# The row of largest scores one group later in layer 0, and another order of work at the start of the program

**Profiler page.** One profiled execution on the slowest core, in us unless ns is written; L12 is line 12 of the kernel. 1 busy time (PEld: TensorE's weight loads), 2 busy tenths in 40 slices (PEclk: granted clock), 3 DMA queues, 4 the chain that ended last, 5 costly groups with the idle time before them and its releaser, 6 DMA issues.

```text
span 2978.4 us, 69056 instructions
## 1 busy us (share of the span) xinstructions
PE 2666.8 (90%) x29020; PEld 1562.5 (52%) x29020; DVE 2062.7 (69%) x3769; ACT 2051.0 (69%) x2427; POOL 1726.2 (58%) x1181
## 2 busy tenths in 40 slices
PE   6899988999889998899988999889988999889995
PEld 3455644556446564465635656356553555536562
DVE  6775767767676667767777587675776758767574
ACT  6676856868568586685766866577666687668683
POOL 5364764747547375573755746457464665647463
PEclk8899999999999999999999999899999999999997
DMA  3000001000100001000010000100002000010000
GB/s 120 23 2 2 2 12 54 2 1 2 34 32 2 1 2 43 23 2 1 2 43 23 2 1 2 44 23 2 1 2 65 2 2 1 1 44 2 2 2 22
DMA packets 32756, 48.15 MB, mean 16 GB/s; under 512 B 5152, under 2 KB 32032, under 8 KB 32448
## 3 DMA queue, kind: packets, MB, share of 16 engines
q1 hardware_dynamic: 30944, 43.13, 4.4%
q10 hardware_dynamic: 1504, 0.61, 0.1%
HBM read 30.95 MB, written 12.58 MB: 15 GB/s over the span
## 4 chain that ended last, share of the span: by engine, by line
PE 45%; POOL 17%; DVE 16%; issue 11%; ACT 10%; DMA 0%; POOLq 0%; ACTq 0%; SPq 0%; DVEq 0%
POOL pl L994 16%; PE ps L547 10%; PE ps L881 7%; PE ps L671 5%; PE ps L842 4%; PE ps L851 4%; PE ps L806 4%; PE ps L844 3%; DVE mxp L950 3%; ACT qa L655 2%; DVE stats L1110 2%; DVE x L1106 2%; ACT p L926 2%; PE ps L1085 2%; ACT ph L912 2%
## 5 line engine op out<-in xcount | busy, mean ns | idle before, releaser
L994 POOL TENSOR_TENSOR pl<-p,ph 128x1024 f16<-128x1024 f32 (+2 forms) x672 | 1088.3, 1632 | 426.1 <-ACT ph L912 418.2
L950 DVE TENSOR_REDUCE mxp<-ps 128x1 f32<-128x512 f32 (+2 forms) x1344 | 778.5, 625 | 258.4 <-PE ps L806 253.0
L926 ACT ACTIVATE p<-ps 128x1024 f32<-128x1024 f32 (+1 forms) x672 | 640.5, 953 | 170.4 <-PE ps L851 169.1
L912 ACT ACTIVATE ph<-p 128x1024 f16<-128x1024 f32 (+1 forms) x672 | 669.3, 996 | 21.4
L881 PEld LDWEIGHTS ps<-v,ph 128*128 128x128 f16 x9600 | 506.2, 97 | 130.9 <-issue 29.9
L881 PE MATMUL ps<-v,ph 128*128 128x65 f16 (+1 forms) x9600 | 531.0, 194 | 18.7 <-POOL pl L994 18.7
L881 PE MATMUL ps<-v,pl 128*128 128x65 f16 x4800 | 509.0, 192 | 0.0
L881 PEld LDWEIGHTS ps<-v,pl 128*128 128x128 f16 x4800 | 446.7, 99 | 0.0
L994 DVE TENSOR_TENSOR pl<-p,ph 128x512 f16<-128x512 f32 (+1 forms) x336 | 284.2, 846 | 183.8 <-ACT ph L912 182.5
L851 PE MATMUL ps<-qc,kc 65*128 65x512 f16 (+3 forms) x1344 | 381.8, 365 | 0.0
L686 POOL TENSOR_TENSOR v<-o,v 128x384 f16<-128x384 f32 x128 | 113.3, 890 | 442.1 <-ACT o L682 442.1
(11 more groups left out here) (188 smaller groups left out, 5152.9 us busy)
## 6 DMA issues: line engine op xcount, KB each, us to landing
xin<-in_x SPq DMA_DIRECT2D x8, 1536.0 KB, 7.0
x<-in_x SPq DMA_DIRECT2D x8, 1536.0 KB, 7.1
out<-x SPq DMA_DIRECT2D x16, 768.0 KB, 3.6
qc<-rowt SPq DMA_DIRECT2D x96, 2.0 KB
o<-in_L_conv_qkv_w SPq DMA_DIRECT2D x2, 576.0 KB, 9.3
p<-in_L_conv_qkv_w SPq DMA_DIRECT2D x1, 576.0 KB, 10.8
x<-in_L_attn_Wq SPq DMA_DIRECT2D x1, 576.0 KB, 11.8
x<-in_L_attn_Wk SPq DMA_DIRECT2D x1, 576.0 KB, 12.5
```

Of the source, the lines that this page charges most:

```text
L912: self.nc.scalar.activation(m.ph[:, i % RING, :, 0:w], m.p32[:, i % RING, :, 0:w], ACT.Copy).then_inc(self.s["hi"], 1)
L926: nc.scalar.activation(m.p32[:, i % RING, :, 0:w], m.ps[:, 2 * (i % 2):2 * (i % 2) + 2, 0:w], ACT.Exp, scale=SCALE).then_inc(s["exp"], 1)
L950: nc.vector.reduce_max(m.mxp[:, h % 2, kh, qt:qt + 1], m.ps[:, bank, 0:w], AX.X).then_inc(s["free"], 1)
L994: engine.tensor_tensor(m.pl[:, i % RING, part, 0:w], m.p32[:, i % RING, part, 0:w], m.ph[:, i % RING, part, 0:w], ALU.subtract).then_inc(s ...
```

**Old kernel.**

| | before |
|---|---|
| time, median of 3 | 2991.14 us |
| the profiled execution | 2980.41 us, span 2978.4 us |
| PE busy | 2666.8 us (90%) |
| DVE busy | 2062.7 us (69%) |
| ACT busy | 2051.0 us (69%) |
| POOL busy | 1726.2 us (58%) |
| mean granted TensorE clock | 0.968 |
| chain that ended last | PE 45%, POOL 17%, DVE 16%, issue 11%, ACT 10% |

**Computes.**

```python
# layer 0, on x normalised in groups of 12 channels
q, k, v = split(gn(x) @ qkv_w + qkv_b)                    # 6 heads of 64
attn = (q * SCALE) @ k.T + rel_h(q, Rh) + rel_w(q, Rw)    # 1024 x 1024 per head
x = x + (softmax(attn) @ v) @ proj_w + proj_b
# layer 1, on tokens
t = x + causal_attention(ln(x), Wq, Wk, Wv) @ Wo + bo
x = t + gelu(ln(t) @ kron(c_fc_1, c_fc_2).T) @ kron(c_proj_1, c_proj_2).T
```

**Modification.** In layer 0 the row moves from step `end` to `end + 1`; in layer 1 it stays. In the prologue, x is loaded first; the FFN transpositions go behind those of x and behind the position tables; normalised units have a buffer each; the turned copy of Q is read by ScalarE from PSUM, with the bias, in place of from the high part in SBUF; the weight parts of layer 1 and of the output projections go behind all pairs; the fourth pair has banks 0 and 1 of its own. In image 0 the position terms are made beside value tiles 2 to 5 in place of 0 to 3.

```diff
-        self.stage = [m.o[:, 0:3, :], m.o[:, 3:6, :],
-                      m.p32[:, 0:2, :, :].rearrange("p a b c -> p (a b c)")[:, 0:3 * C].rearrange("p (a b) -> p a b", a=3),
-                      m.x[:, 0:3, :], m.x[:, 3:6, :]]
+        held = m.p32[:, :, :, :].rearrange("p a b c -> p (a b c)")[:, 0:9 * C].rearrange("p (n a b) -> p n a b", n=3, a=3)
+        self.stage = [held[:, 0], held[:, 1], held[:, 2], m.x[:, 0:3, :], m.x[:, 3:6, :]]
...
         sp.sem_inc(self.stored, STORES)
+        sp.dma_start(self.m.xin[:, :, :], d.x_tiles[0]).then_inc(s["first_in"], 16)
+        sp.dma_start(self.cpin, d.c_proj_1).then_inc(s["ffn_in"], 16)
         sp.dma_start(self.c1in, d.c_fc_1.rearrange("(i p) a -> p i a", p=P)).then_inc(s["ffn_in"], 16)
-        sp.dma_start(self.cpin, d.c_proj_1).then_inc(s["ffn_in"], 16)
-        sp.dma_start(self.m.xin[:, :, :], d.x_tiles[0]).then_inc(s["first_in"], 16)
-        for i, r in enumerate((d.rel_h, d.rel_h, d.rel_w, d.rel_w)):
-            sp.dma_start(self.rel2[:, i, :], r).then_inc(s["rel_in"], 16)
         for i, (src, _, _) in enumerate(self.pieces):
             if i >= self.NS:
                 sp.wait_ge(s["lo_done"], i - self.NS + 1)
             sp.dma_start(self.stage[i % self.NS], src).then_inc(self.loads[i % self.NS], 16)
+            if i == NC_ - 1:
+                for j, r in enumerate((d.rel_h, d.rel_h, d.rel_w, d.rel_w)):
+                    sp.dma_start(self.rel2[:, j, :], r).then_inc(s["rel_in"], 16)
...
-        act.wait_ge(s["cp_mm"], NF)
-        nc.scalar.activation(m.cp[:, :, :], m.ps[:, 4, 0:NF * FA].rearrange("p (a b) -> p a b", a=NF), ACT.Copy).then_inc(s["cp_out"], 1)
-        act.wait_ge(s["c1_mm"], NF)
-        for r in range(2):
-            nc.scalar.activation(m.c1[r * FA:(r + 1) * FA, :], m.ps[0:FA, 1:4, :].rearrange("p a b -> p (a b)"), ACT.Copy).then_inc(s["c1_hi"], 1)
-
         for n in range(2 * NC_):
             act.wait_ge(norm.s["transposed"], norm.s.at("transposed", n + 1))
             norm.copy(act, n, n)
+        act.wait_ge(s["cp_mm"], NF)
+        nc.scalar.activation(m.cp[:, :, :], m.ps[:, 7, 0:NF * FA].rearrange("p (a b) -> p a b", a=NF), ACT.Copy).then_inc(s["cp_out"], 1)
         for i in range(self.NS):
             self.weight_high(act, i)
         for n in range(2 * NC_):
             norm.high(act, n)
+        act.wait_ge(s["c1_mm"], NF)
+        for r in range(2):
+            nc.scalar.activation(m.c1[r * FA:(r + 1) * FA, :], m.ps[0:FA, 1:4, :].rearrange("p a b -> p (a b)"), ACT.Copy).then_inc(s["c1_hi"], 1)
         act.wait_ge(s["biases_in"], 16 * 6)
         for i in range(2 * NPAIR):
-            if self.NS + i < len(self.pieces):
-                self.weight_high(act, self.NS + i)
-            qkv.pair_high(act, i)
-            if i < NPAIR:
-                for parity in range(2):
-                    act.wait_ge(qkv.s["hi"], qkv.s.at("hi", 2 * i + parity + 1))
-                    dst, src = qkv.turned(0, i, parity)
-                    nc.scalar.activation(dst, src, ACT.Copy).then_inc(qkv.s["turned_hi"], 1)
-        act.wait_ge(s["lo_done"], len(self.pieces))
+            for parity in range(2):
+                qkv.pair_high(act, i, (parity,))
+                if i < NPAIR:
+                    dst, _ = qkv.turned(0, i, parity)
+                    rows = own(parity)
+                    nc.scalar.activation(dst, qkv.out2(i)[rows, :].rearrange("p (h w) -> p w h", w=IMG), ACT.Identity,
+                                         bias=m.bqk[rows, i:i + 1]).then_inc(qkv.s["turned_hi"], 1)
+        for i in range(self.NS, len(self.pieces)):
+            self.weight_high(act, i)
...
             norm.normalise_dve(dve, n)
-            if n % 2 == 1:
-                norm.low_dve(dve, n)
+            if n == 3:
+                norm.low_dve(dve, 1)
+        norm.low_dve(dve, 3)
+        norm.low_dve(dve, 5)
...
+        dve.wait_ge(s["c1_hi"], 2)
+        nc.vector.tensor_tensor(m.c1[2 * FA:3 * FA, :], m.ps[0:FA, 1:4, :].rearrange("p a b -> p (a b)"), m.c1[0:FA, :], ALU.subtract).then_inc(s["c1_lo"], 1)
         dve.wait_ge(s["biases_in"], 16 * 6)
+        dve.wait_ge(s["bv_made"], 1)
+        nc.vector.tensor_copy(m.bv16[0:1, :], m.bv[0:1, :])
+        nc.vector.tensor_copy(m.bv16[IMG:IMG + 1, :], m.bv[IMG:IMG + 1, :]).then_inc(s["bias_hi"], 1)
+        dve.wait_ge(s["bias_hi"], 1)
+        nc.vector.tensor_tensor(m.bv16[IMG:IMG + 1, :], m.bv[IMG:IMG + 1, :], m.bv16[IMG:IMG + 1, :], ALU.subtract).then_inc(s["bias_lo"], 1)
-            if 4 + i < len(self.pieces):
-                self.weight_low(dve, 4 + i)
-            qkv.pair_low(dve, i)
-
+            for parity in range(2):
+                if i < NPAIR:
+                    dve.wait_ge(qkv.s["turned_hi"], 2 * i + parity + 1)
+                qkv.pair_low(dve, i, (parity,))
         dve.wait_ge(s["ka_made"], 1)
         for h in (0, 1):
             for p in (1, 2):
                 nc.vector.tensor_copy(m.ka0[other(h), slot(h) + p, :], m.ka0[other(h), slot(h), :])
-        nc.vector.reduce_sum(m.f2sum[:, :], m.cf2[:, :], AX.X)
-        dve.wait_ge(s["bv_made"], 1)
-        nc.vector.tensor_copy(m.bv16[0:1, :], m.bv[0:1, :])
-        nc.vector.tensor_copy(m.bv16[IMG:IMG + 1, :], m.bv[IMG:IMG + 1, :]).then_inc(s["bias_hi"], 1)
-        dve.wait_ge(s["bias_hi"], 1)
-        nc.vector.tensor_tensor(m.bv16[IMG:IMG + 1, :], m.bv[IMG:IMG + 1, :], m.bv16[IMG:IMG + 1, :], ALU.subtract).then_inc(s["const_dve"], 1)
+        nc.vector.reduce_sum(m.f2sum[:, :], m.cf2[:, :], AX.X).then_inc(s["const_dve"], 1)
+        for i in range(4, len(self.pieces)):
+            self.weight_low(dve, i)
...
+        pe.wait_ge(s["first_in"], 16)
+        for n in range(2 * NC_):
+            norm.transposes(pe, n, n).then_inc(norm.s["transposed"], 1)
...
+            if i == 2:
+                pe.wait_ge(s["c1_lo"], 1)
+            if i >= 4:
+                pe.wait_ge(qkv.s["turned_hi"], 2 * (i - 2))
             qkv.pair_products(pe, i, channel_ready=norm.ready if i == 0 else None)
-        pe.wait_ge(s["lo_done"], len(self.pieces))
+        pe.wait_ge(s["bias_lo"], 1)
         pe.wait_ge(s["made"], 1)
-        pe.wait_ge(s["const_dve"], 1)
+
+    def ready(self, pe):
+        pe.wait_ge(self.s["lo_done"], len(self.pieces))
+        pe.wait_ge(self.s["const_dve"], 1)
...
+    def held(self, n):
+        return (self.m.hT, self.m.lT)[n % 2][:, NC_ - 1, :].bitcast(F32)
...
+    def held(self, n):
+        return (self.m.hT, self.m.lT)[n % 2][:, n // 2, :].bitcast(F32)
...
-            steps[end].append(("row", h))
+            steps[end if self.causal else end + 1].append(("row", h))
...
+            if b == 0:
+                w.qkv0.bank, w.qkv0.before = (6, 4, 2, 0, 4, 2), (0, 0, 0, 0, 4, 6)
+            w.with_v = ((0,), (1,), (2,), (3,), (), (), (), ()) if b else ((), (), (0,), (1,), (2,), (3,), (), ())
...
+                if t == 5 and not before:
+                    prologue.ready(pe)
```

More of the change, by code:

```diff
@@ L143, in __init__ @@
         self.c1in = m.pl[:, 0, :, :].rearrange("p a b -> p (a b)").bitcast(F32)[:, 0:NF * FA].rearrange("p (a b) -> p a b", a=NF)
-        self.cpin = m.p32[0:FA, 2:4, :, :].rearrange("p a b c -> p (a b c)")[:, 0:FF]
+        self.cpin = m.o[0:FA, 0:4, :].rearrange("p a b -> p (a b)")
         self.relf = m.pl[:, 1, :, :].rearrange("p a b -> p (a b)").bitcast(F32)[:, 0:2 * NREL].rearrange("p (a b) -> p a b", a=2)
@@ L148, in __init__ @@
         names = ("ffn_in", "first_in", "rel_in", "biases_in", "hi_done", "lo_done", "ident_made", "group_made", "anti_made", "bv_made", "ka_made", "made",
-                 "filled", "zeroed", "cp_mm", "cp_out", "c1_mm", "c1_hi", "c1_lo", "rel_mm", "rel_out", "rel_hi", "bias_hi", "const_dve")
+                 "filled", "zeroed", "cp_mm", "cp_out", "c1_mm", "c1_hi", "c1_lo", "rel_mm", "rel_out", "rel_hi", "bias_hi", "bias_lo", "const_dve")
         self.s = {n: ctx.enter_context(nc.semaphore(f"const_{n}")) for n in names}
@@ L214, in vector @@
         nc.vector.memset(m.kc[0:1, NPAIR:NH, :], MSCALE)
-        dve.wait_ge(s["c1_hi"], 2)
-        nc.vector.tensor_tensor(m.c1[2 * FA:3 * FA, :], m.ps[0:FA, 1:4, :].rearrange("p a b -> p (a b)"), m.c1[0:FA, :], ALU.subtract).then_inc(s["c1_lo"], 1)
         for n in range(2 * NC_):
@@ L324, in tensor @@
         pe.wait_ge(s["ident_made"], 1)
+        pe.wait_ge(s["first_in"], 16)
+        for n in range(2 * NC_):
+            norm.transposes(pe, n, n).then_inc(norm.s["transposed"], 1)
         pe.wait_ge(s["ffn_in"], 32)
         for i in range(NF):
[L327 to L338, removed]
+            nc.tensor.transpose(m.ps[:, 7, i * FA:(i + 1) * FA], self.cpin[:, i * P:(i + 1) * P], m.ident[0:FA, 0:FA]).then_inc(s["cp_mm"], 1)
         pe.wait_ge(s["group_made"], NC_)
         norm.means(pe, 6).then_inc(norm.s["mean_mm"], 1)
+        pe.wait_ge(s["cp_out"], 1)
         norm.variances(pe, 7).then_inc(norm.s["var_mm"], 1)
@@ L346, in tensor @@
```

(20 more changed lines are left out.)

**Estimate beforehand.** TensorE was taken to set the pace of the groups (about 2.5 us each), so removed waits are mostly won. 2991 - 22 (row) - 18 (start) = 2951 us, between 2936 and 2972.

**Outcome.** The kernel now needs 1.0% less time.

The changed kernel took 2952.53 us (median of 6 runs, 2950.46 to 2967.59), the kernel before on the same chips 2989.05 us (median of 6, 2973.71 to 2993.95): a ratio of 0.990, with a 95% interval of 0.9877 to 0.9923, that is about 30 us (23 to 37); the two medians lie 36.5 us apart. The two profiled executions lie 27.6 us apart (spans of 2978.4 and 2950.8 us).

What follows compares the result with a forecast made beforehand.

Steps and rivals of the forecast that it cites:

- the bank that VectorE frees only after the maxima are combined: Layer 0, transposition of a head's maxima: TensorE waits for this bank, 28.2 us in 38 cases, nearly all in layer 0.
- The row's term: Layer 0, row one group later, when the vector engine has caught up: 22 of 28.2 us of waits won.
- the rest comes back as small waits: Layer 0 row waits: of 28.2 us, what remains beyond the 22 us counted as gain returns as small waits.
- The start: The 83 us before the program's first layer-0 softmax, run once: new order saves 18 us in all.
- the normalisation: Program start: with x loaded first and FFN work later, it begins 7 us sooner than 31.4 us.
- the shorter normalisation: Program start: with no shared buffers, the normalisation is about 2 us shorter.
- The Q and K pairs: Program start: ScalarE loses 1.16 us of weight part per Q pair, PSUM copies may get cheaper; 3 to 7 us over three pairs.
- The weight parts behind the pairs: Program start: with the fourth pair's free bank some 5 us more, but 5.4 us of DVE now precedes the first position terms.
- The other side: Layer 0: row's DMA has about 3.4 us; if 4.5 needed, 40 heads lose 44 us, time about 2995; slower: 0.03.

**Why the prediction was right, and which of its terms were too large.**

**The main cause.** Two independent gains. The row of largest scores one group later in layer 0 makes the kernel faster by about 15.5 us when it is changed alone (ratio 0.9948, 0.9932 to 0.9965), and the new order at the start of the program by about 13 us alone (0.9957, 0.9942 to 0.9973); in the traces the whole change has its first scores 11.5 us sooner and its eight layers 0 shorter by 13.7 us, of 27.6 us between the two spans. What the row's place saved is idle time of TensorE: 98.9 us in the eight layers 0 before, 85.6 us after, at the same busy time (1462.2 and 1461.8 us).

**Why the row waited, and why a later place helped.** The prediction put the wait down to the bank that VectorE frees only after the maxima are combined. For heads 1 and 4 of an image that was right (1.3 and 0.5 us each). What it didn't say is why VectorE was late: in head 1 an operation on 8 columns, 0.17 us when undisturbed, took 1.60 us, held until GpSimd's subtraction of 2.13 us ended. In head 2, with the longest wait (1.52 us), the combining operation was not held; VectorE's own subtraction behind it was, 2.63 us in place of 0.68, beside one of 2.15 us on GpSimd. With the combination made by a reduction, which stayed at 0.17 us, the scaling behind it took 1.40 us and the row still waited 1.10 us in place of 1.30. The Trainium skill, "SBUF — State Buffer", section "Who interferes with whom", says that a VectorE instruction with two SBUF inputs contends with a GpSimd instruction that reads SBUF, that one in a two-port mode, which `tensor_scalar` can enter, contends with GpSimd as well, that whichever begins first holds the other up until it has ended, and that `tensor_reduce` on trn2 never contends. The traces agree: up to 1.61 us for the combination with two inputs, up to 1.41 us for the scaling (its mode is not in the trace), and 0.170 to 0.172 us for the reduction. In head 1 the row a group later finds VectorE through with it: the operation is still held there, 1.60 us, but no longer in front of a wait of TensorE.

**The row's term, forecast as 22 us of 28.2 us of waits, was too large.** It measured 13.7 us in the trace and about 15.5 us when changed alone. 24.5 of the 28.2 us lay in layer 0 and all of them went. The step that failed is "the rest comes back as small waits": more than half of what went came back. Per image 3.3 us of the row's waits went and a 1.4 us wait of the output transposition. Back came 1.4 us of wait for the exponentials and 1.1 us more at a normalisation unit's transposition: the row had stood right in front of that unit in head 2, and the unit took over the same wait of 1.5 us. With smaller ones that leaves about 2 us per image in the seven images that prepare a next one. Moving this unit away too did not help: the next maxima then waited 1.98 us at that place, since VectorE is held there whatever stands next. In this kernel the wait behind the held engine was not moved away by moving the one that waits; it went only where the later place had slack.

**The clock, which the prediction left out.** With the row at its old place, TensorE's granted clock fell for a few microseconds behind an idle time of 1.97 us ahead of the row of head 3, in 4 of 7 images before and in 7 of 7 with only the start changed, for 1.6 us each: 6.5 and 11 us. With the row one group later it fell there in 1 of 14 images of the changed kernel and of the one with the row alone; but with the normalisation unit moved as well it fell in 6 of 7, with the same idle time. So the runs show where the clock fell, and not what decides it, and the row's place alone does not. Such dips make single executions differ by several microseconds. In the two profiled executions of before and after nothing of them is left as a gain: TensorE was busy for the same time.

**The start, forecast as 18 us, measured 11.5.** Executions with the same start differ by up to 1.8 us in their first scores (111.0 to 112.8 with the old one, 101.3 to 102.6 with the new one), so some 10 us is the better figure from the traces, beside the 13 us of the start alone. Its parts were not run one by one; what follows is read from the traces. The step that was mis-sized first is the normalisation, forecast 7 us sooner and 3.05 us sooner in fact: x was the first load and still took 11.3 us, since the loads behind it shared the transfer; alone it took 6.8 us. With x loaded alone the normalisation came only 1.66 us sooner still, but there ScalarE's bias loads had been put behind x and kept its first copies back, so the worth of the sooner landing stays open. Of the shorter normalisation, forecast as 2 us, nothing reached the first pair: its products lay between the normalised units before, at a mean granted clock of 0.58, and now ran in one piece from 32.80 to 39.74 us, at 0.59: 6.9 us, where each later pair took 3.9 us at full clock. Their end came 2.1 us sooner than before, not 9. The Q and K pairs gave what was forecast: ScalarE's turned copy fell from 1.94 us, read from SBUF in 16 bits, to 1.10 us, read from PSUM in 32 bits with the bias added, and from the end of the first pair to the first copy out of the last one it took 19.4 us in place of 28.9. Then TensorE itself was the limit. The weight parts behind the pairs did stand in front of the position terms, as expected, and 1.1 us were lost again up to the first scores.

**The other side.** The strongest way to lose was that the row's DMA would come too late. It came late by at most 1.0 us in a few heads (2.9 us in all on TensorE). One group later again, it cost: 43.5 us of waits of TensorE on the DMA and a span of 3029.2 us, 78 us more, about half of it waits and half a lower clock. So the danger was real and one group away.

**The total.** 2951 us was forecast and 2952.53 measured, but that they lie so close is partly luck. The sum behind the forecast was 40 us; the ratio of the runs gives about 30, the two parts changed alone 28.5 together, the profiled executions 27.6, and only the two medians 36.5. The base of the sum, 2991 us, was at the upper end of the runs of before, which lie between 2973.71 and 2993.95 us. The direction and the two mechanisms held, and the row came out as the larger term, though the intervals of the two overlap; both terms were two to three fifths too large.

**What to carry to other kernels.**

Where an engine waits for a bank, look at what the freeing engine was doing: an operation on few columns that is ten times its usual length, and ends together with another engine's, as here, is a sign that it is held, and moving the waiting task helped here only as far as the new place had slack. Before counting a sum of waits as gain, ask for each who stands next on the same resource; here that cost half of it. A transfer that is moved nearer to its use should be measured one step beyond, to know how far the edge is. When a mark that moves with the change (here the row) cuts the stretches that are compared, what happens just ahead of it can seem to vanish.

**What the runs showed of the hardware that was not expected.**

- A VectorE operation of 0.17 us took up to 1.61 us beside GpSimd's subtraction and ended with it, and VectorE's own subtraction of 0.68 us took 2.63 us; a reduction of the same maxima was never held, 0.170 to 0.172 us in 48 cases, but the scaling behind it then was, up to 1.41 us.
- The copy with turned order took ScalarE 1.94 us from SBUF (16-bit) and 1.10 us from PSUM (32-bit, with the bias added); which of these differences makes it was not separated.
- The load of 1536 KB of x took 6.8 us alone at the start of the program, and 11.3 us with the other loads behind it.
- A granted clock that falls behind the same idle time of 1.97 us at one place of each image, for 1.6 us each, in some images and kernels and not in others: 7 of 7, 4 of 7, 1 of 7 and 0 of 7. The place of one task beside it changes this, but does not settle it: with the row one group later it was 0, 1 and, with a normalisation unit moved as well, 6 of 7.
